# A store on another engine's queue in the node projection, and smaller last softmax stretches in layer 0's edges

## What was changed

In `project_nodes` the store of the own scores moves from SyncE's program to ScalarE's, at the same lag of four steps, and SyncE's wait for it to land moves from lag 5 to lag 6. In `edges_0` the 98 groups are cut into twelve stretches of seven groups and three of 6, 5 and 3 (before: fourteen of seven); the seven parts of a stretch's softmax are spread over as many steps as the next stretch has groups, and all seven of the last stretch fall into one step. From group 70 on up to two groups are weighed, added up and divided in one step. The last step that weighs is 100 (before: 109). Buffers, waits and loops are indexed by the new sizes; the arithmetic is the same.

```diff
-                def store_own(b):
-                    wait(sp, drows_done, b)
-                    sp.dma_start(parts_of(d["AD"], b.at(ROWS)), drows[b.slot(4)][:, :, :]).then_inc(own_st[b.slot(4)], 16)
-
                 def own_landed(b):
                     wait(sp, own_st, b, 16)
                     sp.sem_inc(landed, 1)
-                staged(sp, (0, load), (4, store_own), (5, own_landed))
+                staged(sp, (0, load), (6, own_landed))
...
+                def store_own(b):
+                    wait(act, drows_done, b)
+                    act.dma_start(parts_of(d["AD"], b.at(ROWS)), drows[b.slot(4)][:, :, :]).then_inc(own_st[b.slot(4)], 16)
+                staged(act, (0, root), (1, normalise), (2, turned), (3, store), (4, store_own))
...
-    LAG = 12
+    PARTS = 7
+    SIZES = [SG] * 12 + [6, 5, 3]
+    NK = len(SIZES)
+    ends_at = [sum(SIZES[:k + 1]) - 1 for k in range(NK)]
+    of_group = [k for k, size in enumerate(SIZES) for _ in range(size)]
+    part_at = [[ends_at[k] + 1 + i * (SIZES[k + 1] if k + 1 < NK else 1) // PARTS for i in range(PARTS)] for k in range(NK)]
+    weigh_at = []
+    for n in range(NB):
+        ready = part_at[of_group[n]][4] + 1
+        crowd = 2 if n >= 10 * SG else 1
+        step_full = n >= crowd and weigh_at[n - crowd] == weigh_at[n - 1]
+        weigh_at.append(max(ready, weigh_at[n - 1] + (1 if step_full else 0)) if n else ready)
...
+        def parts(s):
+
+            return [(k, i) for k in range(NK) for i in range(PARTS) if part_at[k][i] == s]
+
+        def weighed(s):
+            return [n for n in range(NB) if weigh_at[n] == s]
...
                 for s in STEPS:
-                    if 0 <= s - LAG - 2 < NB:
-                        divide(s - LAG - 2)
-                    if 0 <= s - LAG < NB:
-                        weigh(s - LAG)
-                    if 0 <= s - LAG - 1 < NB:
-                        add_up(s - LAG - 1)
-                    k, i = stage(s)
-                    if i == 0:
-                        scores(k)
...
+                    for n in weighed(s - 2):
+                        divide(n)
+                    for n in weighed(s):
+                        weigh(n)
+                    for n in weighed(s - 1):
+                        add_up(n)
+                    for k, i in parts(s):
+                        if i == 0:
+                            scores(k)
```

More of the change, by code:

```diff
@@ L403, in store @@
                     act.dma_start(parts_of(d["HA"], b.at(ROWS)), rows[b.slot(4)][:, :, 0:HA]).then_inc(rows_st[b.slot(4)], 16)
-                staged(act, (0, root), (1, normalise), (2, turned), (3, store))
+                def store_own(b):
+                    wait(act, drows_done, b)
+                    act.dma_start(parts_of(d["AD"], b.at(ROWS)), drows[b.slot(4)][:, :, :]).then_inc(own_st[b.slot(4)], 16)
+                staged(act, (0, root), (1, normalise), (2, turned), (3, store), (4, store_own))
                 all_landed(act, rows_st, 16)
@@ L446, in edges_0 @@
     S1 = SB + 1
-    LAG = 12
+    PARTS = 7
[10 more added lines that the diff above has]
+        weigh_at.append(max(ready, weigh_at[n - 1] + (1 if step_full else 0)) if n else ready)
+    for k in range(2, NK):
+        assert weigh_at[ends_at[k - 2]] + 1 <= part_at[k][4]
     with ExitStack() as ctx:
@@ L457, in edges_0 @@
         out, msg, total = two("out", [P, SB, HA]), two("msg", [P, G, P]), two("total", [P, ROWS])
-        ends, apart, away = sb("ends", [1, NT + 1], I32), sb("apart", [1, NT]), sb("away", [1, NS, H, S1])
+        ends, apart, away = sb("ends", [1, NT + 1], I32), sb("apart", [1, NT]), sb("away", [1, NK, H, S1])
         same, decay, cont = sb("same", [L, P]), sb("decay", [L, P]), sb("cont", [L, 1])
@@ L491, in place, with tiles_of, before @@
         def place(n):
[L493 to L500, removed]
+            k = of_group[n]
+            return k, NT - (n + 1) * G, SB - (n - ends_at[k] + SIZES[k]) * G
+        def tiles_of(k):
+            return NT - (ends_at[k] + 1) * G, SIZES[k] * G, SB - SIZES[k] * G
+        def parts(s):
+            return [(k, i) for k in range(NK) for i in range(PARTS) if part_at[k][i] == s]
+        def weighed(s):
+            return [n for n in range(NB) if weigh_at[n] == s]
+        def before(k, sizes):
+            return sum(sizes[k % 2:k:2])
+        user, last_user = [], {}
+        for n in range(NB):
+            at = (of_group[n] % 2, place(n)[2])
+            user.append(last_user.get(at))
+            last_user[at] = n
+        STEPS = range(weigh_at[-1] + 3)
         AT_M, AT_D, AT_S, AT_C = 0, 128, 256, 384
@@ L505, in load @@
                 def load(k):
-                    a = NS - 1 - k
+                    t0, tiles, r = tiles_of(k)
                     if k >= 2:
@@ L509, in load @@
                     for h in range(H):
-                        sp.dma_start(drow[k % 2][h * S1:h * S1 + SB, :],
-                                     d["dst_rows"][a * SB:(a + 1) * SB, :]).then_inc(drow_ld[k % 2], 16)
+                        sp.dma_start(drow[k % 2][h * S1 + r:h * S1 + SB, :],
+                                     d["dst_rows"][t0:t0 + tiles, :]).then_inc(drow_ld[k % 2], 16)
                     if k >= 3:
-                        sp.wait_ge(goes_t, SG * (k - 2))
-                    sp.dma_start(goes[k % 3][:, :], d["goes_on"][a * SB:(a + 1) * SB, :].rearrange(
+                        sp.wait_ge(goes_t, ends_at[k - 3] + 1)
+                    sp.dma_start(goes[k % 3][:, r * P:], d["goes_on"][t0:t0 + tiles, :].rearrange(
                         "(o t) e -> o (t e)", o=1)).then_inc(goes_ld[k % 3], 16)
@@ L520, in _ @@
                 for s in STEPS:
[L521 to L525, removed]
+                    for k in range(1, NK):
+                        if ends_at[k - 1] - 2 == s:
+                            load(k)
+                    for n in weighed(s - 2):
+                        k, t0, t = place(n)
                         sp.wait_ge(out_done, n + 1)
                         sp.wait_ge(tail_done, 2 * (k + 1))
-                        sp.dma_start(d["T0"][(a * SB + t) * P:(a * SB + t + G) * P, :].rearrange("(g p) f -> p g f", g=G),
+                        sp.dma_start(d["T0"][t0 * P:(t0 + G) * P, :].rearrange("(g p) f -> p g f", g=G),
                                      out[k % 2][:, t:t + G, :]).then_inc(stored[k % 2], 16)
                 for i in range(2):
-                    sp.wait_ge(stored[i], 16 * SG * len(range(i, NS, 2)))
+                    sp.wait_ge(stored[i], 16 * sum(SIZES[i::2]))
             @block.gpsimd
@@ L535, in _ @@
                 for n in range(NB):
-                    k, a, t = place(n)
-                    if k >= 2:
-                        pool.wait_ge(msg_done, n - 2 * SG + 1)
+                    k, t0, t = place(n)
+                    if user[n] is not None:
+                        pool.wait_ge(msg_done, user[n] + 1)
                     for g in reversed(range(G)):
-                        at = a * SB + t + g
+                        at = t0 + g
                         pool.indirect_dma_start(srow[k % 2][:, t + g, :], None, d["HA"][:, :], bass.IndirectOffsetOnAxis(
@@ L573, in max_over_tiles @@
                 def max_over_tiles(k):
-                    a = NS - 1 - k
                     dve.wait_ge(ends_t, k + 1)
                     if k:
+                        low = tiles_of(k - 1)[2]
                         dve.tensor_copy(slots(AT_M)[:, :, SB:S1], max_row[(k - 1) % 2][:, 0:L].rearrange(
-                            "o (h s) -> o h s", s=S1)[:, :, 0:1]).then_inc(slot_set, 1)
+                            "o (h s) -> o h s", s=S1)[:, :, low:low + 1]).then_inc(slot_set, 1)
                     else:
@@ L582, in max_over_tiles @@
                     dve.tensor_tensor_scan(max_row[k % 2][:, 0:L][:, ::-1],
-                                           away[:, a, :, :].rearrange("o h s -> o (h s)")[:, ::-1],
+                                           away[:, k, :, :].rearrange("o h s -> o (h s)")[:, ::-1],
                                            psS[0:1, AT_M:AT_M + H * S1][:, ::-1], -BIG, op0=ALU.add,
@@ L613, in den_over_tiles @@
                     if k:
+                        low = tiles_of(k - 1)[2]
                         dve.tensor_copy(slots(AT_S)[:, :, SB:S1], den_row[(k - 1) % 2][:, 0:L].rearrange(
-                            "o (h s) -> o h s", s=S1)[:, :, 0:1]).then_inc(den_slot_set, 1)
+                            "o (h s) -> o h s", s=S1)[:, :, low:low + 1]).then_inc(den_slot_set, 1)
                     else:
@@ L669, in divide @@
                     if k >= 2:
-                        dve.wait_ge(stored[k % 2], 16 * SG * (k // 2))
+                        dve.wait_ge(stored[k % 2], 16 * before(k, SIZES))
                     inv = by_edge[k % 2][:, :].rearrange("e (h s) -> e s h", h=H)[:, t:t + G, :]
@@ L679, in _ @@
                 dve.wait_ge(away_set, 2)
-                for h in range(H):
```

(72 more changed lines are left out.)

## What the kernel has to compute

```python
h = relu(layernorm(x)) @ W                          # 50000 x 128
a_src, a_dst = (h * att_src).sum(-1), (h * att_dst).sum(-1)   # four heads each
e = leaky_relu(a_src[src] + a_dst[dst], 0.2)         # edges, and one loop at each node
ex = exp(e - segment_max(e, dst)[dst])
alpha = ex / (segment_sum(ex, dst)[dst] + 1e-16)
x = x + elu(segment_sum(h[src] * alpha, dst) + bias)
```

## The kernel as it stood

| what | value |
|---|---|
| median of 3 runs | 3866.57 us (3864.28 to 3867.09) |
| the profiled execution's own time, and its span | 3867.65 us, 3866.0 us |
| granted TensorE clock over the span, as a share of full speed | 0.784 |
| PE busy | 2788.4 us (72%) |
| DVE busy | 2727.4 us (71%) |
| POOL busy | 2591.6 us (67%) |
| ACT busy | 1119.7 us (29%) |

### One profiled run, no edit

How to read it: one execution, slowest core, us unless ns; L and a number is a source line. 1 busy time by engine, 2 the same in 40 slices (tenths; PEclk the granted TensorE clock), 3 DMA queues, 4 the chain that set the end, 5 groups by cost and what they waited for, 6 DMA issues and landing times. The chain is left out here.

```text
span 3866.0 us, 58192 instructions
## 1 busy us (share of the span) xinstructions
PE 2788.4 (72%) x15606; PEld 2390.3 (62%) x15606; DVE 2727.4 (71%) x7459; ACT 1119.7 (29%) x2425; POOL 2591.6 (67%) x2565
## 2 busy tenths in 40 slices
PE   4666666615656649999999996777777777777774
PEld 2444444413333339999999996776667767666764
DVE  5555555526777769999999985866667676676665
ACT  2223232201111136666666660111111111111111
POOL 2454454567777457777777745777777777777775
PEclk8666666655555569999999998988888888888886
DMA  3333333224544358888888964333333333333331
GB/s 100 70 71 73 73 70 76 71 44 97 111 108 108 92 167 251 257 257 254 253 256 255 257 200 126 111 95 97 100 98 97 100 96 95 101 97 95 98 101 32
DMA packets 467672, 493.84 MB, mean 128 GB/s; under 512 B 91393, under 2 KB 348706, under 8 KB 467379
## 3 DMA queue, kind: packets, MB, share of 16 engines
q1 hardware_dynamic: 224466, 214.52, 19.0%
q0 software_dynamic: 87808, 173.73, 18.7%
q10 hardware_dynamic: 155232, 103.58, 8.6%
HBM read 290.41 MB, written 210.64 MB: 130 GB/s over the span
## 5 line engine op out<-in xcount | busy, mean ns | idle before, releaser
L1359 PE MATMUL e_psK<-WE,e_kTm 128*128 128x128 f32 x6272 | 860.7, 307 | 0.4 <-DVE e_prod L1168 0.4
L1359 PEld LDWEIGHTS e_psK<-WE,e_kTm 128*128 128x128 f32 x6272 | 854.0, 224 | 3.8 <-issue 0.9
L955 POOL DMA_INDIRECT n_t<-scratch_T,n_idx x392 | 568.8, 1451 | 231.3 <-issue 166.6
L376 POOL DMA_INDIRECT ecol<-scratch_AD,dcol x392 | 381.8, 974 | 401.5 <-SPq L289 302.2
L1021 PE MATMUL n_psQ<-WN_hi,n_hi 128*128 128x384 f32 x1568 | 538.0, 343 | 29.8 <-DVE n_lo L944 27.0
L1162 DVE SCALAR_TENSOR_TENSOR e_kTm<-e_et,e_psT 128x512 f32<-128x512 int32 x784 | 476.7, 678 | 114.4 <-PE e_psT L1349 114.0
L1021 PE MATMUL n_psQ<-WN_hi,n_lo 128*128 128x384 f32 x1568 | 528.1, 337 | 0.0
L1021 PE MATMUL n_psQ<-WN_lo,n_hi 128*128 128x384 f32 x1568 | 528.0, 337 | 0.0
L1133 POOL DMA_INDIRECT e_kv<-scratch_KV,scol x392 | 376.8, 961 | 163.7 <-issue 119.1
L1142 POOL DMA_INDIRECT out<-e_mean,sidx x392 | 390.3, 996 | 134.4 <-issue 110.5
L541 POOL DMA_INDIRECT e_srow<-scratch_HA,scol x392 | 372.1, 949 | 135.7 <-issue 121.2
(11 more groups left out here) (227 smaller groups left out, 5133.3 us busy)
## 6 DMA issues: line engine op xcount, KB each, us to landing
n_x<-in_x SPq DMA_DIRECT2D x196, 256.0 KB
scratch_KV<-n_qkv ACTq DMA_DIRECT2D x98, 512.0 KB
scratch_HA<-n_rows ACTq DMA_DIRECT2D x98, 264.0 KB
scratch_T<-e_out SPq DMA_DIRECT2D x98, 264.0 KB
n_ha<-scratch_HA SPq DMA_DIRECT2D x98, 264.0 KB
n_nt<-in_nt_flat SPq DMA_DIRECT2D x98, 256.0 KB, 3.6
out<-n_x SPq DMA_DIRECT2D x98, 256.0 KB
scratch_QX<-n_x SPq DMA_DIRECT2D x98, 256.0 KB
```

Of the source, the lines that this page charges most:

```text
L376: pool.indirect_dma_start(keep["ecol"][:, t, :], None, d["AD"][:, :], bass.IndirectOffsetOnAxis(ap=keep["dcol"][:, t:t + 1], axis=0)).then ...
L955: pool.indirect_dma_start(t0[b.slot(4)][:, g, :], None, d["T0"][:, :], bass.IndirectOffsetOnAxis(ap=idx[b.slot(4)][:, g:g + 1], axis=0)).t ...
L1359: mm = pe.matmul(psK[:, g, :], kTm[n % 2][:, t, g * P:(g + 1) * P], keep["WE"][:, t, :], start=(t == 0), stop=(t == ETYPES - 1))
```

## Expected

It took VectorE's waits for x to bound the projection's steps, with other engines close behind, and a tail of steps behind the last gather in layer 0's edges. Sum: 3866.6 - 215 - 12 = 3640 us, range 3592 to 3712.

## Timing with the edit

The edit saved 5.9% of the run time.

The changed kernel takes 3639.28 us (median of four runs, 3637.85 to 3640.04) against 3865.68 us for the kernel before (3864.28 to 3867.09): 226.4 us less, a ratio of 0.9414 with a 95% interval of 0.9398 to 0.943.

A forecast was written before the change was run, and what follows sets the result against it.

The forecast's parts named there:

- 215 us in the projection: Node projection: 98 steps each 2.2 us shorter, 215 us gained, with bounds of 147 to 245 us.
- 12 us in the edges: Layer 0's edges: ten steps behind the last gather go, less dearer pairs; 12 us gained, 0 to 25.
- The wait for x: Node projection: x's load stands behind a store needing this step's result; moving the store ends up to 261 us of waiting.
- 5.5 us for a step of the projection: Node projection: a step of 7.7 us falls to 5.5 us, with 5.2 to 6.2 as the bounds.
- four gathers at 5.2 us: GpSimd in a projection step: 4 x (0.975 + 0.32 to the next) = 5.2 us, plus the load of their count.
- VectorE's own work at 4.8 us a step: Node projection: VectorE's work with its short gaps, 7.7 - 2.9 = 4.8 us a step.
- ten steps go: Layer 0's edges: of fifteen steps behind the last gather, 4.07 us each and 61 us together, ten go.
- a pair needs nearly two steps' work: Layer 0's edges: a pair of groups costs VectorE and TensorE nearly two steps' work, which reduces the tail's gain.
- The way to the other side: Projection: ScalarE waits for own scores before the next square root, every step 0.3 us longer, 3895 us; chance of slower 0.02.

## Afterwards

### Why the prediction was right in its total, and wrong in both of its terms

**The main cause.** The kernel became faster because VectorE no longer waits for x in the node projection: that wait was 261.3 us, and is 0.0. The change to the projection alone brought 248.4 us (3612.2 against 3860.6 us); the change to the edges alone cost 29.1 us (3889.7 against 3860.6 us), so the kernel is faster without it. The prediction said 3640 us, and 3639.28 was measured, but it had summed gains of 215 us in the projection and 12 us in the edges, where the traces show 254.6 us gained and 26.6 us lost. Both lie outside the bounds that it gave for them, 147 to 245 us and 0 to 25 us. Two errors of about 40 us cancel, so that the total fits is luck. Its range of 3592 to 3712 us is not quite what these bounds add up to, 3597 to 3720 us; the measured time lies in both.

**The wait for x: the mechanism held.** The prediction said that SyncE's load of x came late because it stood behind a store that needed the scores of the running step. Two runs support that, one for each half. With the store left on SyncE's queue but issued one step later, the kernel took 3614.2 us, as fast as with the store on ScalarE: what matters is that the load behind it goes out a step earlier, 6.0 us ahead of its use instead of 3.5 in the steps read. With only the wait for the landing moved by one step, it took 3864.9 us, and VectorE waited 255.0 us for x: it was not the wait for the landing that held the load. The load's own slice on SyncE's queue is 0.34 us long, while in the trace of before the statistics that it feeds start 3.5 us after its issue. The Trainium skill, "Perfetto Trace Analysis", section "Per-instruction lifecycle: what the profiler-reported window actually captures", says that a DMA's data movement lies outside its profiled window; the trace agrees, with those 0.34 and 3.5 us. The Trainium skill, "DMA: Bandwidth & Descriptors", section "Issuing engines are not separate DMA queues", says that issuing from several engines saves only the time that a sequencer takes to issue. Here the issue of that store is 0.35 us a step, 34 us in 98 steps, and 248 were gained: what was saved beyond the issue is a wait in the issuing engine's program. The run with the store left on SyncE came within 2.0 us of the one with it on ScalarE, so which engine issues it made no difference here, which agrees with the Trainium skill there.

**The size of that gain: the step was mis-sized.** The prediction took 5.5 us for a step of the projection, with 5.2 as its lower bound; a group of four gathers now takes 5.10 us. It priced four gathers at 5.2 us and then added for the load of their count and for TensorE, which at a mean clock of 0.66 needed 5.1 us a step and might need more. Neither addition came. The gathers run from 55.79 to 555.84 us, which is 5.10 us for each of 98 groups with the count's load included. And TensorE was not the limit: its mean granted clock was 0.85 once VectorE's waits were gone, and its busy time in a step fell from 5.1 us to about 4.0 (361.47 us in 460 / 5.10 = 90 steps). So 98 x (7.62 - 5.10) = 247 us, and a first gather that starts 7.1 us earlier (62.88 against 55.79), make 254, not 215. VectorE, at 91% busy, stands right beside GpSimd; which of the two would end the step if the other were faster was not tried. The prediction had VectorE's own work at 4.8 us a step, and its steps are now 5.08 us apart without a wait for x. Its comparisons for counting the nodes became slower, from a mean of 250 to 308 ns and from 347 to 394 ns; with four of each in a step that is 0.42 us.

**Layer 0's edges: the sign was wrong.** The step that failed is the 12 us gained, from "ten steps go" of the fifteen behind the last gather, less the dearer pairs. It looked only at the tail, and there it was nearly right: behind ScalarE's pick of the last stretch's scores 48.6 us remain instead of 57.5. (By the schedule nine steps go, as the last step that weighs is 100 instead of 109, and fourteen stood behind that pick: 14 x 4.07 = 57.0 us.) What it left out is that the work taken from the tail has to be done before it, while gathers are still running, and that there was little room. Before, the pick of each of the last four stretches waited over 5 us for its gather; after, the last three did not wait at all, and the 14 steps up to the last pick took 1100.55 - 992.91 = 107.6 us where they had taken 1319.56 - 1247.73 = 71.8. By the schedule these steps now weigh 18 groups instead of 14 and work through three stretches' softmax instead of two. At 4.07 us for a group, and about 12 us for a stretch's parts when they run one behind the other, an estimate is 4 x 4.07 + 12 = 28 us more, most of the 36 us that were lost. The 12 us are read from the last stretch in the timeline of after: 0.28 us for the pick, 0.90 for turning the scores, and 1113.42 - 1102.74 = 10.7 from their first copy to the turned shares:

```profile
1100.88 0.90 PE L749 MATMUL e_psR<-ident,e_score 128*116 128x128 f32 x3 [1.12 <-ACT e_score L834]
...
1102.74 0.26 DVE L588 COPY e_dst_part<-e_psR 116x128 f32<-116x128 f32 x1
...
1112.96 0.46 PE L780 MATMUL e_psR<-ident,e_share 116*128 116x116 f32 x1 [2.41 <-DVE e_share L666]
```

The trace has the sizes: in these 14 steps VectorE was busy for 73.59 us instead of 52.33, which is 21.3 us more work, and the 11.0 us for which it had waited for newly turned scores, its room, were used up. But it also waited 27.3 us for TensorE to turn sums back, instead of 7.1. So some 21 of the 36 us are work, and the rest is, on balance, added waiting inside the crowded steps.

Pairs are dearer than the prediction had them, too. It said that a pair needs nearly two steps' work. In the tail a pair's step takes 1129.90 - 1120.23 = 9.67 us, where two steps had taken 8.14. The timeline of after shows why:

```profile
1120.23 1.27 DVE L674 TENSOR_TENSOR e_msg<-e_srow,e_psW 128x512 f32<-128x512 f32 x2
...
1123.04 1.09 PE L789 MATMUL e_psT<-ident,e_msg 128*128 128x128 f32 x4 [3.46 <-DVE e_total L689]
...
1128.16 1.08 PE L802 MATMUL e_psB<-ident,e_total 128*128 128x128 f32 x4 [0.88 <-DVE e_out L702]
...
1129.90 1.28 DVE L674 TENSOR_TENSOR e_msg<-e_srow,e_psW 128x512 f32<-128x512 f32 x2
```

TensorE's transposes of the first group's messages (1123.04) wait for a running sum ("e_total"), since the pair takes both of the PSUM buffers that TensorE turns messages into, and the older sum comes behind both weighings in VectorE's order; and the second turn back (1128.16) waits for the first division. But pairs by themselves cost only 4.9 us: with fourteen stretches of seven and pairs from group 70 on the kernel took 3858.7 against 3853.8 us. The other 24 of the 29 us appear only with the three small stretches beside the pairs. That they come from the work pulled ahead of the last gather is argued from the picks and the busy times above; no run had the small stretches without pairs. About 10 us of it also show as a stop of GpSimd, which waited once 9.87 us for VectorE to free a buffer.

**The way to the other side.** The prediction's strongest way to a slower kernel was that ScalarE, which takes its work in order, would wait for the own scores before its next square root and so lengthen every step. It did not: ScalarE still waits 211.9 us for VectorE's variance ahead of them, so the wait for scores fits into time in which it had nothing to do.

### What to carry to other kernels

A load that is issued in program order behind a store waits for whatever the store waits for; look at which step's result that is, and let the store lag one step more, or issue it from another engine, so that the loads stay a step ahead. When a tail is to be shortened by doing its work earlier, first ask whether the engines that do it have idle time before the tail: here VectorE had about 11 us of such room in two stretches, and 21 us of work more were put in. A total that comes out right does not show that its terms were; look at each stage by itself.

### What the runs showed of the hardware that was not expected

TensorE's busy time is not a fixed price. For the same matrix work in the projection it was 5.1 us a step at a mean granted clock of 0.66, with the engine busy for 66% of the time, and 4.0 us at 0.85, with the engine busy for 79%. Both means mix the two levels: the clock records have 1.00 (2.4 GHz) for 239 of 740 us before and for 319 of 460 us after, and 0.50 (1.2 GHz) for the rest. In layer 0's edges, up to the last gather, TensorE was busy for 266.49 of 497 us before and 270.70 of 507 us after, and there the clock was 0.50, 1.2 GHz, in both kernels.

VectorE's time for one and the same instruction is not fixed either. In the step of the kernel after around 306 us the last pair of its comparisons takes 0.49 and 0.47 us, where the two pairs before it take 0.23 to 0.24 and 0.34 us; the last pair starts 0.6 us behind the start of a gather on GpSimd, which takes 1.04 us instead of 0.94. Comparisons of over 0.42 us stand in 83 of the 98 steps after, and in 3 before. That the gathers slow them is not shown: no run moved the gathers against them.
